# Norm stage of a graph network: the store of the transposed groups issued by ScalarE instead of SyncE

## The diff under test

The store of the transposed group moves from SyncE's program to ScalarE's. SyncE now only issues loads, each behind the wait for the activations four groups back. ScalarE issues the store of the transposed group g-2 at the end of step g, behind the store of `h` of group g. Its copies into an `hT` buffer wait for that buffer's last store as before. Bytes, tiles, buffers and all other instructions stay.

```diff
@@ norm_phase, block.sync @@
-                def store_hT(at):
-
-                    n = dm.N - dm.FULL * ROWS if at.last(NG) else ROWS
-                    wait_alone(sync, s_turned, KC * at.g + KC, s_held)
-                    sync.dma_start(hT_out[:, bass.ds(at.g * ROWS, n)].rearrange("(c p) n -> p c n", p=P),
-                                   hT[at.slot(4)][:, :, 0:n]).then_inc(s_hTst[at.slot(4)], 16)
-
                 def load(at):
                     if not at.below(4):
                         wait_alone(sync, s_h, at.g - 3, s_held)
                     rows_dma(sync, x, x4[at.slot(4)], at.g, dm, at.last(NG), s_x[at.slot(4)])
-                    if not at.below(3):
-                        store_hT(at.shift(-3))
                 over_all(sync, NG, load, lead=8)
-                for d in (-2, -1, 0):
-                    store_hT(end.shift(d))
-                for s in range(4):
-                    sync.wait_ge(s_hTst[s], 16 * uses_of(NG, s, 4))
@@ norm_phase, block.scalar @@
+                def store_hT(at):
+
+                    n = dm.N - dm.FULL * ROWS if at.last(NG) else ROWS
+                    act.wait_ge(s_turned, KC * at.g + KC)
+                    act.dma_start(hT_out[:, bass.ds(at.g * ROWS, n)].rearrange("(c p) n -> p c n", p=P),
+                                   hT[at.slot(4)][:, :, 0:n]).then_inc(s_hTst[at.slot(4)], 16)
+
                 def step(at):
@@
                     rows_dma(act, h_out, h4[at.slot(4)], g, dm, at.last(NG), s_st[at.slot(4)], store=True)
+                    if not at.below(2):
+                        store_hT(at.shift(-2))
                 over_all(act, NG, step, lead=8)
                 turned(end)
+                store_hT(end.shift(-1))
+                store_hT(end)
+                for s in range(4):
+                    act.wait_ge(s_hTst[s], 16 * uses_of(NG, s, 4))
```

## The computation

```python
def _layernorm(x, axis=-1, eps=1e-05):
    m = jnp.mean(x, axis=axis, keepdims=True)
    v = jnp.var(x, axis=axis, keepdims=True)
    return (x - m) / jnp.sqrt(v + eps)

    h = jnp.maximum(_layernorm(x, axis=-1), 0.0)
    x = x + _L0_gnn_ref(h, edge_index, ...)
    h = jnp.maximum(_layernorm(x, axis=-1), 0.0)
    x = x + _L1_gnn_ref(h, edge_index, ...)
    return x
...
        # in _L0_gnn_ref, atom is h
        feat_align = jnp.concatenate([atom[src], atom[dst]], axis=-1)
        s = feat_align @ W_align.T + b_align
...
        gh = atom @ W_hh.T + b_hh
```

## Baseline

| what | value |
|---|---|
| time before, median of 3 (lowest to highest) | 5821.61 us (5819.2 to 5825.23) |
| the profiled execution's own time; its span | 5825.54 us; 5823.8 us |
| granted TensorE clock, mean over the span | 0.947 |
| busy share of the span: PE, PEld, DVE, ACT, POOL | 91%, 71%, 74%, 48%, 36% |
| queue q1 (SyncE's), q10 (ScalarE's), q0 (GpSimd's) | 647.40 MB, 358.44 MB, 188.20 MB |
| issues of `nrm_x<-in_x`, `h<-nrm_h`, `hT<-nrm_hT` | 97 of 512 KB each, besides the partial last group |

### Its profile

The page is one execution under the profiler, slowest core; times in us unless marked ns, Lnnn a source line. Parts: engine busy times, 40 slices in busy tenths (PEclk is TensorE's granted clock), DMA queues, the critical chain, the costliest instruction groups (busy, mean ns, idle before and its releaser), DMA issues. The chain is left out here.

```text
span 5823.8 us, 98093 instructions
## 1 busy us (share of the span) xinstructions
PE 5291.3 (91%) x26028; PEld 4108.9 (71%) x26028; DVE 4338.7 (74%) x11755; ACT 2820.9 (48%) x4672; POOL 2120.2 (36%) x2211
## 2 busy tenths in 40 slices
PE   7998888849979999999999998969989988899798
PEld 6886666638868888888888886844449977455677
DVE  7788999958867777777777775448879943566566
ACT  5664333314435555555555554435547844455333
POOL 2222555536523333333333334744430066444000
PEclk8778999979989999999999998989999999899999
DMA  8994000016644444444444444979979988898899
GB/s 269 322 332 136 1 1 1 1 49 207 216 159 133 142 140 138 137 140 144 136 138 141 143 130 161 314 235 345 329 267 328 343 275 293 284 306 289 309 393 379
DMA packets 896954, 1194.95 MB, mean 205 GB/s; under 512 B 75902, under 2 KB 633140, under 8 KB 896870
## 3 DMA queue, kind: packets, MB, share of 16 engines
q1 hardware_dynamic: 493862, 647.40, 34.2%
q10 hardware_dynamic: 311232, 358.44, 17.4%
q0 software_dynamic: 91776, 188.20, 10.5%
HBM read 673.67 MB, written 565.88 MB: 213 GB/s over the span
## 5 line engine op out<-in xcount | busy, mean ns | idle before, releaser
L1898 POOL DMA_INDIRECT gi_a<-raw,all_dst_last x392 | 413.5, 1055 | 451.2 <-DVE gi_sum L2004 384.0
L1500 POOL TENSOR_TENSOR gru_rstd<-gru_rstd,all_minus_half 128x4 f32<-128x4 f32 x98 | 102.5, 1046 | 1157.5 <-DVE gru_shift L1721 1157.5
L1491 POOL DMA_INDIRECT gru_c<-context,all_src_last x392 | 472.5, 1205 | 116.4 <-issue 105.2
L1615 ACT ACTIVATE gru_new<-gru_pre,gru_bias 128x512 f32<-128x512 f32 x196 | 142.0, 725 | 755.8 <-DVE gru_pre L1685 755.8
L2085 ACT ACTIVATE go_aT<-go_yt,all_coef 128x512 f32<-128x512 f32 x392 | 296.5, 804 | 287.4 <-DMA go_yt<-yT 273.0
L647 DVE TENSOR_SCALAR sg_same<-sg_keyrow,sg_ids 128x128 f32<-128x128 f32 x784 | 211.6, 343 | 276.5 <-PE sg_keyrow L600 273.9
L615 PE MATMUL sg_total<-sg_msg,sg_same 128*128 128x256 f32 x1568 | 368.8, 389 | 50.3 <-DMA sg_msg<-z,all_dst_otherT 21.3
L2121 PE MATMUL go_prod<-all_w2b,go_aT 128*128 128x256 f32 x1568 | 364.6, 387 | 50.8 <-ACT go_aT L2085 50.8
L2121 PEld LDWEIGHTS go_prod<-all_w2b,go_aT 128*128 128x128 f32 x1568 | 291.9, 191 | 124.0 <-ACT go_aT L2085 71.3
L2149 DVE TENSOR_TENSOR go_lin<-go_prod,go_wide 128x512 f32<-128x512 f32 x392 | 261.4, 687 | 149.6 <-PE go_prod L2121 144.9
L664 ACT COPY sg_out<-sg_total 128x512 f32<-128x512 f32 x392 | 229.4, 585 | 294.6 <-PE sg_total L615 294.6
(11 more groups left out here) (368 smaller groups left out, 15687.0 us busy)
## 6 DMA issues: line engine op xcount, KB each, us to landing
raw<-sg_out SPq DMA_DIRECT2D x98, 1024.0 KB
yT<-gi_y ACTq DMA_DIRECT2D x194, 512.0 KB
go_yt<-yT SPq DMA_DIRECT2D x194, 512.0 KB
nrm_x<-in_x SPq DMA_DIRECT2D x97, 512.0 KB
h<-nrm_h ACTq DMA_DIRECT2D x97, 512.0 KB
hT<-nrm_hT SPq DMA_DIRECT2D x97, 512.0 KB
gru_hT<-hT SPq DMA_DIRECT2D x97, 512.0 KB
gru_x<-in_x SPq DMA_DIRECT2D x97, 512.0 KB
```

The costliest lines, as they stand in the source:

```text
L1491: pool.indirect_dma_start(c4[g % 4][:, k, :], None, ctx_dram, bass.IndirectOffsetOnAxis(ap=edges.last[:, n:n + 1], axis=0)).then_inc(s_c[g ...
L1898: pool.indirect_dma_start(a4[at.slot(4)][:, 2 * j:2 * j + 2, :].rearrange("p k c -> p (k c)"), None, raw, bass.IndirectOffsetOnAxis(ap=edg ...
```

## Forecast, written ahead of the run

The prediction took TensorE (96% busy) and the DMA engines (98 to 100%) to bound the norm stage. Of at most about 18 us of TensorE idle time it counted half: 5821.6 - 9 = 5813 us, range 5796 to 5828.

## Measured

About level: a run takes 0.38% less time than it did.

The changed kernel takes 5795.59 us (median of 7, 5787.02 to 5806.38) against 5820.92 us for the kernel before (7 runs, 5811.72 to 5825.46). The ratio is 0.9962 with a 95% interval of 0.9950 to 0.9974, so 15 to 29 us less. The forecast was 5813 us, from 5796 to 5828. The median lies 0.4 us under the low end of that range; the ratio put on the earlier median, 5821.61 x 0.9962 = 5799.5 us, lies inside.

A forecast was written before the change was run, and what follows sets the result against it.

The forecast's parts named there:

- The load will leave some 5 us earlier, and the waits for x nearly vanish: Norm stage, SyncE's loads: leaving some 5 us earlier, about one more step of lead; VectorE's 41.2 us of waits nearly vanish.
- ScalarE hides the new issue: Norm stage, ScalarE: one more issue a group, about 0.40 us, hidden in 0.83 us of idle time before its activations.
- slower outcome of 5836 us: Norm stage: 0.15 us a group of new issue shows in 98 groups, loads gain nothing; slower by over 0.2%: chance 0.10.
- At most about 18 us can come back, because TensorE idles no more than that: Norm stage, TensorE: idle some 11 us in 291 us, about 18 us scaled to 470 us, capping the gain; half counted.
- A lower clock under denser work takes part of the gain: Norm stage, TensorE: a lower clock under denser work, or near-full queues, takes part of the at most 18 us.
- The DMA engines are 98 to 100% busy and bound the stage too: Norm stage: DMA engines 98 to 100% busy at 322 to 332 GB/s, bounding it at once with TensorE, 96% busy.

## Looking back

### Why the direction was right and the size too small

**The cause.** The changed kernel took 0.9962 (0.9950 to 0.9974) of the time before because SyncE's loads no longer stand behind a store that waits for later work, so that VectorE no longer waits for `x` (41.2 us before, 4.5 us after), TensorE has shorter gaps and spends less time at half of its clock. In the old program the load of group g+1 stood behind the store of group g-3, whose copies ScalarE makes only behind the activations of g-2, a whole step after the buffer for g+1 was free. A kernel that kept the store on SyncE's queue, but put it two places later, took 5798.08 us, ratio 0.9956 (0.9940 to 0.9973): the whole gain. A kernel that moved the store to ScalarE's queue, but left SyncE's wait for the copies in place, took 5818.86 us, ratio 0.9993 (0.9982 to 1.0003): none. So the order of waits in one engine's program is the cause, and the queue that the store rides on is not.

The forecast was 5813 us, 9 us less, from 5796 to 5828. The measured gain, 22 us by the ratio (15 to 29), is more than twice that. The result lies at the very edge of the range, 5799.5 us by the ratio and 5795.6 us by the median, and the forecast held a change within 0.2% for likelier (0.50) than the 0.38% that came (0.40 for faster by over 0.2%). The direction and the way to it were right; that the range held is owed to its width.

The Trainium skill, "DMA: Bandwidth & Descriptors", section "Issuing engines are not separate DMA queues", says that transfers started by different engines end up on the same 16 DMA engines and interleave, so that another issuer saves only issuing time. This case agrees: moving the stage's 98 stores (97 of 512 KB and the partial last group) to another issuer alone gave 0.9993.

**"The load will leave some 5 us earlier, and the waits for x nearly vanish": right.** In the steps read from the two traces the load left 6.0 us behind the activations that freed its buffer before the change, and 0.25 us behind them after it. VectorE's waits for `x` fell from 41.2 us in 47 times to 4.5 us in one, the first load of all. The kernel that keeps the store on SyncE's queue two places later has 4.4 us, the one that moves only the queue 38.6 us.

**"ScalarE hides the new issue": right, as far as can be seen.** In the step read from the trace it begins in the shadow of the second copy, and the next activations wait for GpSimd until 1.27 us after its end (253.27 to 254.54). Over the stage at most some 3 us can be put down to it (ScalarE's idle time before its activations without a visible wait, 3.3 us before and 6.0 us after), and the kernel that leaves the store with SyncE is no faster beyond the noise (5798.08 against 5795.59 us). The forecast's slower outcome of 5836 us rested on this issue showing and the loads gaining nothing; the loads did gain.

**"At most about 18 us can come back, because TensorE idles no more than that": wrong, and this is the step that made the size too small.** The forecast took 9 us, half of that bound. TensorE's idle time did give back little, 4.4 us of the stage (21.1 to 16.7). But its busy time for the same 2744 matmuls fell by 23.0 us, from 449.7 to 426.7, which the bound had taken as fixed. Busy time at a mean clock of 0.73 isn't a ceiling: the same eight transposes take 1.07 us at full clock and 1.95 us at half, and neighbouring groups of them start 3.6 us apart where both run at full clock and 6.32 us apart where both run at half, in both kernels alike. What changed is how much of the work fell to which clock. Summed from the trace's records of the granted clock, TensorE worked 253 us of the stage at half clock before and 205 us after. Time at half clock does half of the work, so 48 us less of it is worth 24 us.

These are two single profiles, and part of such a difference can be chance. The runs' own clocks say how much is steady. The time that the half clock costs is about (1 - mean clock) x span if TensorE is busy in it, an estimate from each run's clock and span: 302 us in the mean of 19 runs of the kernel before, 288 us over 7 runs of the changed kernel, 285 us over 4 runs of the one with the store two places later, 305 us over 10 runs of the one that moves only the queue. The mean spans are 24.5, 24.8 and 3.4 us below the first. So of the 25 us that either kernel without the waits gains, 14 and 17 us come with the higher clock, each with a standard error of about 4 us, and the kernel that keeps the waits gains nothing by the clock.

**"A lower clock under denser work takes part of the gain": wrong.** The clock rose, from a mean of 0.73 to 0.77 over the stage. In the traces each fall of the clock stood just behind a short gap in TensorE's work (the last section has the rows), and with the loads early there were fewer long gaps behind the stage's start: seven of over 1 us before, one after. That the gaps bring on the falls fits this, but no run here changes the gaps alone, so it is not shown.

**Where the rest of the waits went.** With half of the score products left out of both kernels, TensorE was idle for 25% of the stretch from 30 to 420 us with the loads held back and 20% with them free (292.40 and 312.71 us busy of 390), and freeing the loads brought 57.9 us (5807.93 to 5749.99), the stage giving 53.2 us for 53.7 us of removed waits. With all products it gave 27.4 for 36.7. TensorE did take part of the gain, as the forecast had it, but a quarter of it by the two profiles, or some 40% by the ratio's 22 us, rather than the more than half that a bound of 18 us on 41 us of waits meant.

**"The DMA engines are 98 to 100% busy and bound the stage too": wrong.** The changed kernel moved 350 GB/s with the same share, and with half of the products left out 385 GB/s. Shares of 0.97 to 1.06 went with anything from 322 to 385 GB/s, so the share alone doesn't tell that the engines are at their most. The profile of before already showed 393 GB/s in another stage, the most of its forty slices.

**What a better sum would have been.** First, TensorE's busy time had to be split by clock. Of the 145 us from 145 to 290 us in the kernel before, at a mean clock of 0.71, TensorE was busy for 139; at full clock the same work would have taken about 139 - 0.29 x 145 = 97 us, an estimate from these two numbers and the trace's having no idle time of TensorE at half clock. VectorE was busy for 111 us. Neither bounds the gain at the 6 us that TensorE idled. Second, the loop through a held-back load can be read from the same trace. A load left at 283.07; VectorE stood idle 1.79 us for it, until 289.59; and then:

```profile
293.69 2.08 ACT L1274 ACTIVATE nrm_h<-nrm_x,nrm_shift,nrm_rstd 128x256 f32<-128x256 f32 x4 [2.75 <-POOL nrm_shift L1217]
296.94 0.40 SPq L1151 DMA_DIRECT2D hT<-nrm_hT  x1
297.68 0.40 SPq L701 DMA_DIRECT2D nrm_x<-in_x  x1
```

The last line is the load three groups later, 14.61 us for three groups, 4.87 us each. Two loads three groups apart are three times the stage's pace (4.76 us) from each other whatever bounds it, so the length alone says nothing; that each link waited for the one before says that the loop bound this turn. VectorE waited so in 47 of 98 groups, and its own round of instructions needs at most 4.0 us (the pace of the kernel with half of the products and free loads, where it is 92% busy). That says that much of the 41 us of waits was on the path.

### What to carry to other kernels

In an engine's instruction stream a wait holds back every DMA behind it, so order the issues by when their waits are met, not by group number: a store that waits for late work goes behind the loads whose buffers are free already, and moving it to another engine's queue is only one way to that. A load that leaves one step late costs one buffer of the ring: divide the time of the loop from load to load by the groups that it really carries, and look whether each link waits for the one before. Don't take a high busy share of TensorE at a reduced clock, or of the DMA engines below the GB/s that the same program reaches elsewhere, as the bound on what a change can give.

### What the runs showed of the hardware

TensorE's clock fell just behind short gaps in its work, and it stayed down while TensorE was busy without any gap. In the kernel before, the granted clock is 1.00, the 2.4 GHz level, from 237 to 241.2 us and 0.50, the 1.2 GHz level, from 241.5 to 268 us:

```profile
237.47 1.84 PE L1233 MATMUL nrm_dots<-nrm_halves,nrm_hT 128*128 128x2 f32 x16
240.80 1.54 PE L1424 MATMUL nrm_turn<-all_ident,nrm_h 128*128 128x128 f32 x8 [1.49 <-ACT nrm_h L1274]
242.14 1.51 PE L1241 MATMUL nrm_hist<-nrm_ohh,nrm_ohl 128*128 128x392 bf16 x4
```
```profile
241.50:268.00 26.50, 26.50 (x118) 23.81 (x118) 18.83 (x95) 15.65 (x31) 6.82 (x10) 0.50 0.95 312
```

In the changed one:

```profile
260.62 1.09 PE L1424 MATMUL nrm_turn<-all_ident,nrm_h 128*128 128x128 f32 x8 [0.44 <-ACT nrm_h L1268]
261.54 1.39 PE L1228 MATMUL nrm_hist<-nrm_ohh,nrm_ohl 128*128 128x392 bf16 x4
```
```profile
262.00:275.00 13.00, 13.00 (x58) 11.61 (x57) 9.87 (x51) 9.30 (x18) 2.78 (x5) 0.50 1.06 376
```

The gap before the fall is 1.49 us in the first and 0.44 us in the second. It is so with all 18 falls of this stage before and all 17 after: each came 0.2 to 1.2 us behind the end of a gap of 0.25 to 1.57 us. A gap doesn't always bring a fall: with half of the score products left out and the loads held back, TensorE idled for 2.21 us up to 343.06 us, and the clock was still 1.00 from there to 347.9 us. The Trainium skill, "TensorE: Matmul & The Clock Gate", section "What's actually happening", has the gate follow how busy TensorE has been recently, with the throttled state as the default that activity releases. The falls behind gaps agree; the 26.50 and 13.00 us above, busy throughout at 0.50, don't, if activity is read as the busy time of this profile. Leaving out half of the score products (all of a group's take 3.41 us at half clock, of the 6.32 us from group to group) raised the mean clock from 0.73 to 0.78 with the loads held back, and from 0.76 to 0.81 with the loads free, though TensorE then idled more.
